# Moving four tiles of a first FFN from the front loop into a later stage of a macaron gated-delta-rule layer

## What was changed

The front loop runs over 12 tiles instead of 16. The FFN halves of tiles 12 to 15, the transposes of tiles 13 to 15, and the second norm and transpose of tiles 12 to 15 are placed between the chunks of stages M and P of slab 0, in banks 5, 6 and 7 (lists LATE_M and LATE_P: F a half, T and U the transposes before and after the FFN, C and D their copies on ScalarE). The front keeps its two iterations that run out, so 8 projections of slab 0 lie in it instead of 12, and 16 in stage B. The x tiles 10 to 15 get other buffers and are loaded at other places of the SyncE queue (10 and 11 two iterations later than before, 12 to 15 in a new order), the stores of tiles 12 to 15 move into M, and the transposed second norm of tiles 12 to 15 is gathered in the buffer of oT and is dumped behind M's blocks. The key norms of slab 0 stand before projection 11 and no longer in the front. The core of the diff:

```diff
+
+FRONT = 12
+R_OF = (0, 1, 2, 3, 4, 5, 6, 7, 0, 1, 4, 5, 2, 3, 0, 1)
+
...
+LATE_M = ("F12a", "F12b T13", "F13a", "F13b U12", "T14 F14a", "F14b U13", "T15 F15a", "F15b")
+LATE_M_DVE = ("F12a", "F12b U12", "T14 F13a", "F13b U13", "T15 F14a", "F14b U14", "F15a", "F15b U15")
+LATE_M_ACT = ("", "C13", "U12", "T14 D12", "C14 U13", "T15 D13", "C15 U14", "")
+LATE_P = ("U14", "", "U15", "", "", "", "", "")
+LATE_P_ACT = ("U15 D14", "", "D15", "", "", "", "", "")
+
...
+def late(sl, names):
+
+    return [(x[0], int(x[1:3]), int(x[3:] == "b")) for x in names.split()] if sl == 0 else []
 
...
     e.wait_ge(s.fwV, 8)
     e.wait_ge(s.fwA, 4)
     pe_transpose_tile(e, m, s, 0, 0, (3,))
-    for i in range(NTT + 2):
-        if i < NTT:
+    for i in range(FRONT + 2):
+        if i < FRONT:
             pe_ffn_first(e, m, s, i, 0)
-        if i + 1 < NTT:
+        if i < FRONT:
             pe_transpose_tile(e, m, s, 0, i + 1, (3,))
-        if i < NTT:
+        if i < FRONT:
             pe_ffn_first(e, m, s, i, 1)
-        if 0 <= i - 2 < NTT:
+        if i >= 2:
             if i == FIRST + 1:
                 e.wait_ge(s.gA, at(G_A, 0, "relu"))
             pe_transpose_tile(e, m, s, 1, i - 2, (4,))
@@ -501,9 +533,24 @@
             pe_gate_logits(e, m, s, 0)
         if i >= FIRST:
             pe_projection(e, m, s, 0, i - FIRST)
-        if i == NTT - 1:
-            e.wait_ge(s.ffV[0], 2 * NTT - 2)
-            pe_key_norms(e, m, s, 0)
+
+
+def pe_late(e, m, s, steps):
+
+
+    for kind, p, half in steps:
+        if kind == "F":
+            e.wait_ge(s.tpA[0], p + 1)
+            if p > FRONT:
+                e.wait_ge(s.ffV[0], 2 * p - 1 + half)
+            pe_ffn_half(e, m, s, 0, p, half, 5 + half)
+        elif kind == "T":
+            if p > FRONT + 1:
+                e.wait_ge(s.tpA[1], p - 1)
+            pe_transpose_tile(e, m, s, 0, p, (7,))
+        elif kind == "U":
+            e.wait_ge(s.tpA[0], min(p + 2, NTT))
+            pe_transpose_tile(e, m, s, 1, p, (7,))
 
 
...
 
 def pe_slab(e, m, s, sl):
-    for n in range(NTT + 2 - FIRST, 24):
+    for n in range(FRONT + 2 - FIRST, 24):
+        if n == 11:
+            e.wait_ge(s.ffV[0], 2 * FRONT)
+            pe_key_norms(e, m, s, sl)
         if n == 13:
-            e.wait_ge(s.ffV[0], 2 * NTT)
             pe_gate_terms(e, m, s, sl)
...
@@ -645,6 +696,7 @@
                               m.kq[r0:r0 + 64, k0:k0 + 128], start=True, stop=True)
             mm.then_inc(s.mT, 1)
         pe_behind(e, m, s, behind(sl, ("W1a", "", "W1b", "T0", "W2a", "W2b", "F0a", "")[chl]))
+        pe_late(e, m, s, late(sl, LATE_M[chl]))
 
 
...
             sl, ("F0b", "T1 W3a", "W3b", "F1a", "F1b T2", "F2a", "F2b T3", "F3a F3b")[i],
             ("F0b", "", "", "T1 W3a", "", "W3b", "", "F1a")[i]))
+        pe_late(e, m, s, late(sl, LATE_P[i]))
 
 
...
     dve_norm(e, m, s, 0, 1)
     dve_ffn_weights(e, m, s)
-    for i in range(NTT):
+    for i in range(FRONT):
         n = i - FIRST - 1
         if n == 0:
             e.wait_ge(s.const, CONSTS)
-        if i + 2 < NTT:
-            e.wait_ge(s.xin[(i + 2) % NRA], 16 * ((i + 2) // NRA + 1))
-            dve_stats(e, m, s, 0, i + 2, 0)
+        e.wait_ge(s.xin[R_OF[i + 2]], 16 * r_use(i + 2))
+        dve_stats(e, m, s, 0, i + 2, 0)
         if n >= 0:
             dve_conv_second(e, m, s, 0, n)
-        if i + 2 < NTT:
-            dve_stats(e, m, s, 0, i + 2, 1)
+        dve_stats(e, m, s, 0, i + 2, 1)
         if n >= 0:
             dve_conv_third(e, m, s, 0, n)
         dve_ffn_add(e, m, s, 0, i, 0, ffn_bank(i, 0))
...
-    first = NTT - FIRST - 1
+    first = FRONT - FIRST - 1
     for n in range(first, 24):
         dve_conv_second(e, m, s, sl, n)
         if n > first:
             dve_conv_last(e, m, s, sl, n - 1)
-        if n == 11:
+        if n == 12:
             dve_key_norms(e, m, s, sl)
         dve_conv_third(e, m, s, sl, n)
     dve_conv_last(e, m, s, sl, 23)
@@ -1004,9 +1055,9 @@
     if sl > 0:
         e.wait_ge(s.dT, done(D_T, SLAB * sl))
     else:
-        e.wait_ge(s.nrm[1], NTT)
+        e.wait_ge(s.nrm[1], FRONT)
         for i in range(NRE, NRA):
-            e.wait_ge(s.rst[i], 16 * (NTT // NRA))
+            e.wait_ge(s.rst[i], 16 * R_OF.count(i))
     dve_behind(e, m, s, behind(sl, "W0a W0b"))
     for ch in range(SLAB * sl, SLAB * sl + SLAB):
         c = ch % UCH
@@ -1020,6 +1071,17 @@
                          m.pp[2 + hg].rearrange("p (g w t) -> p w g t", g=4, w=2)
                          ).then_inc(s.mV, 1)
         dve_behind(e, m, s, behind(sl, ("W1a", "", "W1b", "", "W2a", "W2b", "F0a", "")[ch % SLAB]))
+        dve_late(e, m, s, late(sl, LATE_M_DVE[ch % SLAB]))
+
+
+def dve_late(e, m, s, steps):
+
+
+    for kind, p, half in steps:
+        if kind == "F":
+            dve_ffn_add(e, m, s, 0, p, half, 5 + half)
+        else:
+            dve_norm(e, m, s, int(kind == "U"), p)
 
...
+def act_late(e, m, s, steps):
+
+
+    for kind, p, half in steps:
+        if kind == "C":
+            act_transposed_x(e, m, s, 0, p, 7)
+        elif kind == "D":
+            act_transposed_x2(e, m, s, p, 7)
+        else:
+            act_rstd(e, m, s, int(kind == "U"), p)
+            if kind == "U":
+                act_norm(e, m, s, p)
 
 
...
 def act_slab(e, m, s, sl):
-    for n in range(NTT + 1 - FIRST, 24):
+    for n in range(FRONT + 1 - FIRST, 24):
         act_conv(e, m, s, sl, n)
+        if n <= 8:
+            act_square(e, m, s, sl, n - 1)
+        if n == 10:
+            act_key_norms(e, m, s, sl)
...
         act_behind(e, m, s, behind(sl, ("N0", "", "", "N1 T0", "", "", "N2", "")[ch % SLAB]))
+        act_late(e, m, s, late(sl, LATE_M_ACT[ch % SLAB]))
 
 
...
     e.wait_ge(s.kV, SLAB * (sl + 1))
     e.wait_ge(s.rP, SLAB * (sl + 1))
+    if sl == 0:
+        e.wait_ge(s.x2d[3], 16)
     for ch in range(SLAB * sl, SLAB * sl + SLAB):
         chl = ch % SLAB
         e.wait_ge(s.dT, at(D_T, ch, "u"))
...
         e.wait_ge(s.dT, done(D_T, SLAB * sl))
+    if sl == 0:
+        pool_nmr(e, m, s, 1, 12)
+        pool_norm(e, m, s, 0, 14)
     for k in range(2):
         if sl == 0:
-            e.wait_ge(s.x2d[2 + k], 16)
+            e.wait_ge(s.x2d[2 - k], 16)
         e.memset(m.xy[k][:].bitcast(F32), 0.0).then_inc(s.zP, 1)
+        if sl == 0 and k == 0:
+            pool_nmr(e, m, s, 1, 13)
+            pool_norm(e, m, s, 0, 15)
+    if sl == 0:
+        pool_nmr(e, m, s, 1, 14)
+        pool_nmr(e, m, s, 1, 15)
     pool_behind(e, m, s, behind(sl, "N0 N1 N2"))
 
...
 def sp_x_load(e, m, s, i):
-    if i >= NRA:
-        e.wait_ge(s.rst[i % NRA], 16 * (i // NRA))
-        e.wait_ge(s.nrm[1], i - NRA + 1)
-    e.dma_start(out=m.Rt[i % NRA][:], in_=m.x_in[i * 128:(i + 1) * 128, :]).then_inc(s.xin[i % NRA], 16)
+    b = R_OF[i]
+    if r_use(i) > 1:
+        e.wait_ge(s.rst[b], 16 * (r_use(i) - 1))
+        e.wait_ge(s.nrm[1], max(p for p in range(i) if R_OF[p] == b) + 1)
+    e.dma_start(out=m.Rt[b][:], in_=m.x_in[i * 128:(i + 1) * 128, :]).then_inc(s.xin[b], 16)
+
+
+def sp_r_out(e, m, s, i):
+    e.wait_ge(s.ffV[0], 2 * (i + 1))
+    e.dma_start(out=m.scr_r[i * 128:(i + 1) * 128, :], in_=m.Rt[R_OF[i]][:]).then_inc(s.rst[R_OF[i]], 16)
 
...
-    for i in range(NTT):
-        e.wait_ge(s.ffV[0], 2 * (i + 1))
-        e.dma_start(out=m.scr_r[i * 128:(i + 1) * 128, :], in_=m.Rt[i % NRA][:]).then_inc(s.rst[i % NRA], 16)
-        if 2 <= i < NTT - NRA + 2:
-            sp_x_load(e, m, s, i + NRA - 2)
+    for i in range(FRONT):
+        sp_r_out(e, m, s, i)
+        x = {2: 8, 3: 9, 5: 12, 6: 10, 7: 11, 8: 13, 10: 14, 11: 15}.get(i)
+        if x is not None:
+            sp_x_load(e, m, s, x)
         if i >= 6:
             sp_first_weights_out(e, m, s, i - 6)
-        if i >= 10 and (i - 6) % 4 == 0:
-            sp_x2_dump(e, m, s, (i - 6) // 4)
+        if i == 10:
+            sp_x2_dump(e, m, s, 1)
 
 
...
 def sp_slab(e, m, s, sl):
-    for n in (10, 11):
+    sp_first_weights_out(e, m, s, 6)
+    sp_x2_dump(e, m, s, 2)
+    for n in range(7, 12):
         sp_first_weights_out(e, m, s, n)
-    sp_x2_dump(e, m, s, 3)
-    for p in range(NRE):
-        sp_r_load(e, m, s, p)
     for g in range(RING, 2 * RING):
...
         sp_rows(e, m, s, 2 * sl + 1, 2 * h, 2 * h + 2, s.row[1 + h])
+        if sl == 0 and h == 0:
+            sp_r_out(e, m, s, 12)
     blocks(e, m, s, sl, 0)
+    if sl == 0:
+        sp_r_out(e, m, s, 13)
+        sp_r_out(e, m, s, 14)
     blocks(e, m, s, sl, 1, (0,))
+    if sl == 0:
+        sp_r_out(e, m, s, 15)
     sp_blocks_load(e, m, s, sl)
+    if sl == 0:
+        sp_x2_dump(e, m, s, 3)
+        for p in range(NRE):
+            sp_r_load(e, m, s, p)
     if sl > 0:
         for use in wo_uses(sl - 1):
             sp_ring_load(e, m, s, USE_AT[use] + RING)
```

More of the change, by code:

```diff
@@ L39, with r_use, normed_buffer @@
 EARLY = 14
+FRONT = 12
+R_OF = (0, 1, 2, 3, 4, 5, 6, 7, 0, 1, 4, 5, 2, 3, 0, 1)
+def r_use(i):
+    return R_OF[:i + 1].count(R_OF[i])
```

(59 more changed lines are left out.)

## What the kernel has to compute

```python
x = x + 0.5 * ffn(layernorm(x))       # first FFN: 1024x1024 matrix built from two small factors
x = x + attn(layernorm(x))
x = x + 0.5 * ffn(layernorm(x))       # second FFN, the same weights

def attn(x):
    q, k, v = (conv4(x @ W.T) for W in (Wq, Wk, Wv))   # causal, 4 taps, per channel
    g, beta = log_sigmoid(x @ Wg.T), sigmoid(x @ Wb.T) # one of each for each of 16 heads
    k = k / max(norm(k), 1e-12); q = q * 64 ** -0.5
    for t in range(2048):                              # state S: 64 x 64 for each head
        delta = outer(v_t - S k_t, k_t)
        S = exp(g_t) * S + beta_t * delta
        o_t = S q_t
    return o @ Wo.T
```

## The kernel as it stood

| | us |
|---|---|
| time before, median of 3 runs (range) | 793.69 (791.65 to 838.82) |
| the profiled execution, its own time | 793.98 |
| its span on the slowest core (all cores 776.1 to 792.4) | 792.4 |
| TensorE matmul busy, share of the span | 659.5, 83% |
| VectorE busy | 547.0, 69% |
| ScalarE busy | 366.7, 46% |
| GpSimd busy | 252.4, 32% |

### Profiler output for the unedited kernel

One profiled execution on the slowest core, in us unless ns is written; L12 is line 12 of the kernel. 1 busy time (PEld: TensorE's weight loads), 2 busy tenths in 40 slices (PEclk: granted clock), 3 DMA queues, 4 the chain that ended last, 5 costly groups with the idle time before them and its releaser, 6 DMA issues.

```text
span 792.4 us, 25121 instructions; the slowest of 8 cores (776.1 to 792.4 us)
## 1 busy us (share of the span) xinstructions
PE 659.5 (83%) x9136; PEld 342.7 (43%) x9136; DVE 547.0 (69%) x916; ACT 366.7 (46%) x716; POOL 252.4 (32%) x380
## 2 busy tenths in 40 slices
PE   3897999869869986899789788898999887477896
PEld 3343444424435553444355444343555333145452
DVE  5565897785778678668777598587858975533453
ACT  2366786535347453444455444335745443234332
POOL 2242331232163363140623441406335321460210
PEclk9999999995589999899999999998999998777999
DMA  8599998842046254240635541406363211252101
GB/s 218 135 204 262 231 249 318 256 132 18 15 50 152 69 109 116 68 116 32 58 114 173 164 128 17 127 2 92 112 219 122 64 12 22 39 101 79 56 29 79
DMA packets 141863, 90.33 MB, mean 114 GB/s; under 512 B 109780, under 2 KB 114052, under 8 KB 140774
## 3 DMA queue, kind: packets, MB, share of 16 engines
q1 hardware_dynamic: 111840, 79.18, 35.7%
q0 software_dynamic: 4560, 8.77, 7.0%
q10 hardware_dynamic: 25344, 0.79, 1.8%
HBM read 67.52 MB, written 32.05 MB: 126 GB/s over the span
## 4 chain that ended last, share of the span: by engine, by line
PE 55%; DVE 13%; issue 12%; DMA 9%; ACT 5%; POOL 3%; ACTq 2%; SPq 1%; DVEq 1%; POOLq 0%
PE ps L542 14%; PE ps L460 11%; PE ps L766 6%; PE ps L644 2%; PE ps L437 2%; PE ps L457 2%; DMA xy<-scr_t 2%; DMA scr_m<-ma 2%; PE ps L637 2%; DMA sst<-scr_m 2%; PE ps L695 2%; PE ps L726 2%; DVE cacc L949 2%; DVE xtmp L1048 2%; PE ps L737 1%
## 5 line engine op out<-in xcount | busy, mean ns | idle before, releaser
L542 PE MATMUL ps<-x2s,wring 128*128 128x512 bf16 x400 | 101.5, 401 | 1.2 <-issue 1.1
L1429 POOL TENSOR_SCALAR lncol<-lncol 128x1 f32<-128x1 f32 x48 | 13.5, 282 | 239.5 <-ACT lncol L1164 239.2
L940 DVE SCALAR_TENSOR_TENSOR cacc<-ps,cconvw,cacc 128x510 f32<-128x510 f32 x96 | 71.3, 742 | 19.6 <-ACT cacc L1232 16.8
L904 DVE SCALAR_TENSOR_TENSOR R<-ps,R 128x512 f32<-128x512 f32 x64 | 43.8, 686 | 55.5 <-PE ps L460 55.4
L949 DVE SCALAR_TENSOR_TENSOR cacc<-ps,cconvw,cacc 128x511 f32<-128x511 f32 x96 | 71.7, 747 | 8.1 <-issue 0.3
L766 PE MATMUL ps<-wring,oT 128*128 128x512 bf16 x256 | 65.5, 401 | 11.1 <-DVE vst L965 5.8
L1232 ACT ACTIVATE cacc<-ps,cconvb,cconvw 128x509 f32<-128x509 f32 x96 | 74.1, 772 | 0.0
L873 DVE BATCH_NORM_STATS2 lnst<-R 128x6 f32<-128x512 f32 x96 | 63.7, 686 | 8.9 <-DMA R<-x 3.2
L460 PE MATMUL ps<-wR,xTt 128*128 128x512 bf16 x256 | 69.4, 396 | 0.0
L1292 ACT ACTIVATE ex<-ps 128x512 f32<-128x512 f32 x64 | 34.8, 595 | 59.6 <-PE ps L637 59.3
L554 PE MATMUL ps<-x2s,wring 128*128 128x512 bf16 x240 | 60.0, 380 | 1.8 <-DVE kq L965 0.9
(11 more groups left out here) (144 smaller groups left out, 1366.1 us busy)
## 6 DMA issues: line engine op xcount, KB each, us to landing
wring<-scr_w SPq DMA_DIRECT2D x96, 256.0 KB, 4.4
R<-x SPq DMA_DIRECT2D x16, 512.0 KB, 10.9
scr_r<-R SPq DMA_DIRECT2D x16, 512.0 KB, 8.9
R<-scr_r SPq DMA_DIRECT2D x16, 512.0 KB, 7.1
out<-R SPq DMA_DIRECT2D x16, 512.0 KB, 4.9
scr_x2t<-x2b SPq DMA_DIRECT2D x3, 1024.0 KB, 6.4
x2s<-scr_x2t SPq DMA_DIRECT2D x3, 1024.0 KB, 6.5
wring<-wk POOLq DMA_DIRECT2D x4, 512.0 KB, 11.1
```

The source lines that it names most:

```text
L542: mm = e.matmul(m.pp[tile_bank(sl, n)], slot[:, j * 128:(j + 1) * 128], m.x2s[:, j * 512:(j + 1) * 512], start=(j == 0), stop=(j == 7))
L904: e.scalar_tensor_tensor(r[:, cols], m.pp[bank], 0.5, r[:, cols], ALU.mult, ALU.add).then_inc(s.ffV[f], 1)
L940: e.scalar_tensor_tensor(acc[:, 2:512], ps[:, 0:510], m.convw(1, n), acc[:, 2:512], ALU.mult, ALU.add).then_inc(s.cv1, 1)
```

## Measured

The edit cost 1.4% of the run time.

The kernel after took 801.23 and 807.89 us, the kernel before 790.05, 791.65 and 793.69 us. Runs in which cores of one die were at a lower clock are left out of every ratio here (813.48 and 855.96 us after, 838.82 us before; with them the median after is 810.68 us). The ratio is 1.0137, with a 95% interval of 1.0083 to 1.0191: slower by 1.4%, clear of noise. Both times lie outside the 776 to 798 us of the prediction. The profiled execution took 801.23 us, its slowest core 799.7 us.

What follows compares the result with a forecast made beforehand. TensorE was taken to bound the front and M, VectorE the slab stage between. M's end moves -18.7 + 2 + 11 = -6 us, with perhaps 1 to 2 us more behind it: 786 us, 776 to 798 in 8 of 10 cases.

Steps and rivals of the forecast that it cites:

- The front saves four iterations of 6.92 us, 27.7 us: Front loop, where TensorE is full: four iterations fewer at 6.92 us each take 27.7 us away.
- Later loads of two x tiles cost 2 us there: Front: x tiles 10 and 11, loaded about 8 us before use, take 10.9 us to land; 2 us counted.
- Four projections that leave the front cost 2.24 us each: Slab stage behind the front, VectorE full: four added projections at 2.24 us each give 9.0 us back.
- M grows from 16.8 to 28 us: Stage M of slab 0: moved work lengthens it from 16.8 to 28 us, so 11 us of the gain go back.
- its factor from slab 1: M of slab 1 took 23.2 us for some 19 us of work; that scaled M of slab 0's 23 us.
- the slow first half: Start of M of slab 0: a slow first half, counted within the 28 us with no size of its own.
- The way to the slower side: M of slab 0 at half clock throughout: M takes 45 us, the time is about 804 us; held for unlikely.
- The last halves run while the blocks go through memory: Behind M of slab 0: the last halves and tile 15 run during the blocks' trip through memory; no cost counted.
- a higher clock behind M gives 1 to 2 us back: Behind M of slab 0: a higher clock may give 1 to 2 us more.
- 18.7 that I had counted on before the loads: Start of M of slab 0: 27.7 us saved less 9.0 us for projections, so 18.7 us earlier, near 158.4.

## Review

### Why the prediction was wrong

The prediction said 786 us, with 776 to 798 in 8 of 10 cases, and stage M of slab 0 (the products and exponents of its eight chunks) ending 6 us sooner. The kernel took 801.23 and 807.89 us: 1.4% slower (ratio 1.0137, 1.0083 to 1.0191), about 11 us, and M of slab 0 ended 7.3 us later. The main cause is what the moved tiles cost in their new place. Between the chunks of M they make that stage 35.6 us long where it was 16.8, so it ends at 200.8 us and not at 193.5. The front and the stage between it and M (stage B, which makes the projections that the front does not) give back only 11.4 us, where 16.7 were forecast. With the moved work left out of M and of the stage behind it, M took 16.8 us again and the kernel was 2.0% faster than before (0.9798). (Times of stages in this part are medians over the eight cores, where no core is named.)

The steps, one by one:

1. *The front saves four iterations of 6.92 us, 27.7 us.* Right: its last FFN half ends 27.66 us sooner.
2. *Later loads of two x tiles cost 2 us there.* Wrong but small: nothing of the 27.7 us was lost, though the loads of x took 11.4 us to land (median of the page). Why they cost nothing was not tested.
3. *Four projections that leave the front cost 2.24 us each, 9.0 in all, since VectorE paces that stage.* Wrong. On the slowest core they cost 16.6 us. The tail of the stage did keep the rate of 2.24 us. But the row that I read it from (VectorE busy 9.12 of 10 us) is of that tail in the kernel before, and ten microseconds earlier VectorE was busy only 7.69 of 10 there. The first part of the stage was not paced by VectorE: TensorE, in order, waited 3.3 us for the key norms and then took 3.6 us for the gate terms at half clock, and VectorE stood 5.8 us for want of projections. In the kernel before, the key norms were made in the front's last iteration and the same wait was 0.5 us. With the gate terms two projections later, M started at 160.8 us and not at 165.2, so 4.4 of the 7.6 us missed are this. For the other 3.2 us I have only readings of the trace, not tested: a wait of 2.6 us for a copy as the front runs out and the squares of the keys among ScalarE's convolutions.
4. *M grows from 16.8 to 28 us.* This is the step that failed most, by 7.6 us (the late start of M missed by 5.3). The direction was right, and so were the costs of a piece: at full clock 1.1 us for a chunk and 2.05 for a half. Three things were mis-sized. First, the lists put seven halves and not six ahead of the last product. TensorE's own work up to there was thus 8 x 1.09 + 7 x 2.05 + 5 x 0.45 = 25.3 us (the last term is the transposed tiles), not 23. Second, TensorE waited 4.4 us for ScalarE's copies: a transpose stood directly ahead of the half that reads it, and all transposes shared one bank. Third, the clock. On the slowest core the first chunk and half ran at half clock and took 2.4 us more for it, and the seventh half and the last chunk took 2.7 us more. 25.3 + 4.4 + 5.1 = 34.8 us, and VectorE's last multiply ends 1.0 us behind TensorE's last product: 35.8 of the 36.4 us of that core. Waits and clock together were due 9.5 us. The forecast had 5 us for them, and its factor from slab 1 (23.2 for 19 us of work, so 23 becomes 28.1) used those up, with nothing left for the slow first half that it names. With the transposes ahead and in two banks M took 30.9 us; with TensorE kept busy ahead of M, 31.6; with both, and the gate terms later, 28.8.
5. *The way to the slower side is a clock at half through all of M.* It named a factor that did play a part, with the wrong size. By the windows of M on the slowest core (0.56 of full over 6 us, 0.57 over the last 9) the clock was at half for about 13 of 36 us, and on most cores for less. M would have taken 45 us on that way and took 36. That its 804 us lies close to the two times measured is chance: M was shorter, but it began later.
6. *The last halves run while the blocks go through memory, and a higher clock behind M gives 1 to 2 us back.* It did not. From the end of M to the start of M of slab 1 the kernel before took 123.2 us and the kernel after 124.6, of which the transfer of the blocks behind M is 7.7 and 8.5. So M of slab 1 began 8.7 us later. Of the 11 us of the whole kernel the rest is within its interval (0.8 to 1.9%, which is 6.6 to 15.2 us).

On the clock, the rows say it first: ahead of M TensorE did nothing for 4.3 us, and the granted clock was 0.56 of full for the next 6 us. With 18 filling matmuls in that gap it was 1.00, on all eight cores. The Trainium skill, in "TensorE: Matmul & The Clock Gate", section "Part 1: The HAM clock gate", says that the throttled state is the default and that activity releases it. By that rule M starts slow when TensorE has idled ahead of it, and the traces agree: 0.50 before and 0.56 after, each behind 4.3 us of idle time, and 1.00 with the filling. For the release they agree only in part: with the halves between the chunks the clock was back at 1.00 by 172 us, but in the kernel before TensorE was busy 10.00 of 10 us in M and stayed at 0.50.

What brought the second stretch at half clock, from 194 us on, is open. It came after waits of 0.5 and 1.4 us around the last transposed tile, and with those waits gone the clock was 1.00 to 195 us. But with TensorE kept busy ahead of M the same waits stayed, and on six of eight cores the second stretch did not come. The Trainium skill, in "TensorE: Matmul & The Clock Gate", section "HAM oscillation — how this bites in real kernels", tells of waits for loads between bursts of matmuls that bring the low clock back each time; these runs do not show that the short waits here did so.

The half clock of the kernel before also hides something from a price list. M's own products took 2.0 us a chunk there and 1.1 in the kernel after, so about 7 us of TensorE's time were on offer in M. That they were not enough is plain from the sum: the halves and transposes moved ahead of its last product are 16.6 us (7 x 2.05 + 5 x 0.45). Even with all three mends together (transposes earlier and in two banks, gate terms later, TensorE filled ahead of M) the moved work costs 12.0 us in M (28.8 against 16.8), against 14.8 gained ahead of it, of the 18.7 that I had counted on before the loads.

### What to carry to other kernels

Work moved off one stage where TensorE is full into another where it is full gains only if the second has idle time or a low clock to give back. So sum TensorE's busy time of the new stage from the program's lists, piece by piece, up to the instruction that releases the next stage. Then place what crosses engines (transpose, copy, use) at least one slot apart and in separate banks: here TensorE, which takes its work in order, stood up to 1.4 us for each such trip, 4.4 us in all. When a pipeline's front is cut short, look at what stood in its last iterations: one-off steps with a long chain, as the norms and gate terms here, move into the place where the pipeline is thin. And read what paces a stage from several stretches of it, not from one in its tail.

### What was not expected of the hardware

Filling 4.3 us of idle TensorE with 18 matmuls whose result nobody reads took 4.0 us off M of slab 0 (35.6 to 31.6 us, medians of eight cores). That is more than the 2.4 us that the first stretch at half clock had cost: on six of eight cores the later stretch did not come either, with the same copies waited for. M started 0.7 us later with it, and M of slab 1 only 0.8 us sooner, so little of it is seen further on; the ratio went from 1.0137 (1.0083 to 1.0191) to 1.0047 (1.0010 to 1.0084).

Where in M the clock falls is not settled by M's own instructions. With the gate terms two projections later, M began 4.4 us sooner with nothing changed in it, and its length was 33.2, 36.3 or 39.4 us by core: 33.2 on cores that began it at 159.6 to 160.7 us and 39.4 on the one that began it at 162.2, though one that began at 160.2 took 36.3.

A busy TensorE can stay at half clock. In the kernel before and with the moved work left out, the granted clock was 0.50 through all of M on every core but one, where it fell 0.7 us after M's start. TensorE was busy 10.00 of 10 us there.

The transfer of the blocks behind M (from VectorE's last multiply of M to its first use of them) took 7.7 us before, 8.5 after, and 10.4 with the moved work left out, medians of the cores. Nothing here shows why.
